# Expert routing on VectorE rewritten: second best as the maximum of seven others, group ranks by one difference and one compare, mask, rounding and packing fused

## What was changed

In `groups` the best and second best of each group of eight were found by two trees of pairwise maxima and minima; now one tree gives the best, the seven losers of its comparisons are kept side by side in a wider `top`, and one reduction takes their maximum. The rank of a group was the number of groups that are greater, plus the equal ones ahead of it (four instructions on 256 columns); now one subtraction and one compare with a table of 0 and a tiny negative number, which decides ties. Threshold and mask product become one instruction. In `slots` the two instructions of a rounding (add a large number, subtract it) become one, and in `rows_of_slots` three instructions of the packing of row numbers become two.

```diff
+TIE = -1.2e-38
+PAGES4 = SLOTS - G_ROWS
...
-        top = sb("top", [P, S, NG, 8])
+        top = sb("top", [P, S, NG, 11])
...
-        gm = sb("gm", [P, S, NG])
...
-            c.link(g.memset(before[:, :, :], 1.0))
+            c.link(g.memset(before[:, :, :], TIE))
...
-                c.step(v.tensor_tensor(hi, all8[:, :, 0:4], all8[:, :, 4:8], ALU.max))
-                c.link(v.tensor_tensor(lo, all8[:, :, 0:4], all8[:, :, 4:8], ALU.min))
-                c.step(v.tensor_tensor(mid, hi[:, :, 0:2], hi[:, :, 2:4], ALU.min))
-                c.step(v.tensor_tensor(lo2, lo[:, :, 0:2], lo[:, :, 2:4], ALU.max))
-                c.link(v.tensor_tensor(hi2, hi[:, :, 0:2], hi[:, :, 2:4], ALU.max))
-                c.link(v.tensor_tensor(lo2, lo2, mid, ALU.max))
-                c.step(v.tensor_tensor(mid[:, :, 0:1], hi2[:, :, 0:1], hi2[:, :, 1:2], ALU.min))
-                c.step(v.tensor_tensor(mid[:, :, 1:2], lo2[:, :, 0:1], lo2[:, :, 1:2], ALU.max))
-                c.link(v.tensor_tensor(hi[:, :, 0:1], hi2[:, :, 0:1], hi2[:, :, 1:2], ALU.max))
-                c.link(v.tensor_tensor(lo[:, :, 0:1], mid[:, :, 0:1], mid[:, :, 1:2], ALU.max))
-                c.link(v.tensor_tensor(gs[:, :, :], top[:, :, :, 0], top[:, :, :, 4], ALU.add))
-
-                other = gs[:, :, :].unsqueeze(2).to_broadcast([P, S, NG, NG])
-                own_g = gs[:, :, :].unsqueeze(3).to_broadcast([P, S, NG, NG])
-                c.step(v.tensor_tensor(gt[:, :, :, :], other, own_g, ALU.is_gt))
-                c.link(v.tensor_tensor(ge[:, :, :, :], other, own_g, ALU.is_equal))
-                c.link(v.tensor_tensor(ge[:, :, :, :].rearrange("p s g k -> p s (g k)"),
-                                       ge[:, :, :, :].rearrange("p s g k -> p s (g k)"),
+                tops = top[:, :, :, :].rearrange("p s g k -> p (s g) k")
+                pairs = ge[:, :, :, :].rearrange("p s g k -> p (s g) k")
+                c.step(v.tensor_tensor(tops[:, :, 4:8], all8[:, :, 0:4], all8[:, :, 4:8], ALU.min))
+                c.link(v.tensor_tensor(tops[:, :, 0:4], all8[:, :, 0:4], all8[:, :, 4:8], ALU.max))
+                c.step(v.tensor_tensor(tops[:, :, 8:10], tops[:, :, 0:2], tops[:, :, 2:4], ALU.min))
+                c.link(v.tensor_tensor(pairs[:, :, 0:2], tops[:, :, 0:2], tops[:, :, 2:4], ALU.max))
+                c.step(v.tensor_tensor(tops[:, :, 10:11], pairs[:, :, 0:1], pairs[:, :, 1:2], ALU.min))
+                c.link(v.tensor_tensor(pairs[:, :, 2:3], pairs[:, :, 0:1], pairs[:, :, 1:2], ALU.max))
+                c.link(v.tensor_reduce(pairs[:, :, 3:4], tops[:, :, 4:11], AX.X, ALU.max))
+                c.link(v.tensor_tensor(gs[:, :, :], ge[:, :, :, 2], ge[:, :, :, 3], ALU.add))
+
+                c.link(v.tensor_tensor(gt[:, :, :, :], gs[:, :, :].unsqueeze(2).to_broadcast([P, S, NG, NG]),
+                                       gs[:, :, :].unsqueeze(3).to_broadcast([P, S, NG, NG]), ALU.subtract))
+                c.link(v.tensor_tensor(gt[:, :, :, :].rearrange("p s g k -> p s (g k)"),
+                                       gt[:, :, :, :].rearrange("p s g k -> p s (g k)"),
                                        before[:, :, :].rearrange("p g k -> p (g k)").unsqueeze(1)
-                                       .to_broadcast([P, S, NG * NG]), ALU.mult))
-                c.link(v.tensor_tensor(gt[:, :, :, :], gt[:, :, :, :], ge[:, :, :, :], ALU.add))
+                                       .to_broadcast([P, S, NG * NG]), ALU.is_gt))
                 c.link(v.tensor_reduce(rank[:, :, :], gt[:, :, :, :], AX.X, ALU.add))
-                c.link(v.tensor_scalar(gm[:, :, :], rank[:, :, :], TOPG - 0.5, None, ALU.is_lt))
-                c.link(v.tensor_tensor(masked[:, :, :].rearrange("p s (g k) -> p s g k", g=NG), choice[:, :, :, :],
-                                       gm[:, :, :].unsqueeze(3).to_broadcast([P, S, NG, NE // NG]), ALU.mult))
+                c.link(v.scalar_tensor_tensor(out=masked[:, :, :].rearrange("p s (g k) -> p s g k", g=NG),
+                                              in0=rank[:, :, :].unsqueeze(3).to_broadcast([P, S, NG, NE // NG]),
+                                              scalar=TOPG - 0.5, in1=choice[:, :, :, :], op0=ALU.is_lt, op1=ALU.mult))
...
-                c.link(v.tensor_scalar(pages[:, old, :], filled[:, old, :], ROUND, None, ALU.add))
-                c.link(v.tensor_scalar(pages[:, old, :], pages[:, old, :], ROUND, None, ALU.subtract))
+                c.link(v.tensor_scalar(pages[:, old, :], filled[:, old, :], ROUND, ROUND, ALU.add, ALU.subtract))
...
-                c.step(v.tensor_scalar(at[:, :], at[:, :], 9, 9, ALU.logical_shift_right, ALU.logical_shift_left))
-                c.link(v.tensor_tensor(at_hi[:, :], at_hi[:, :], at_lo[:, :], ALU.bitwise_or))
-                v.tensor_tensor(rows8[:, m * S * 8:(m + 1) * S * 8], at_hi[:, :], at[:, :], ALU.bitwise_or)\
+                c.link(v.scalar_tensor_tensor(out=at_hi[:, :], in0=at[:, :], scalar=PAGES4, in1=at_hi[:, :],
+                                              op0=ALU.bitwise_and, op1=ALU.bitwise_or))
+                v.tensor_tensor(rows8[:, m * S * 8:(m + 1) * S * 8], at_hi[:, :], at_lo[:, :], ALU.bitwise_or)\
                     .then_inc(rows_ready, 1)
```

## The program it belongs to

```python
scores = jax.nn.sigmoid(x @ gate_w.T)                     # T x 64
scores_for_choice = scores + gate_bias[None, :]
grp = scores_for_choice.reshape(T, NG, E // NG)           # 8 groups of 8 experts
group_scores = jnp.sum(jax.lax.top_k(grp, 2)[0], axis=-1) # best + second best of each group
_, gidx = jax.lax.top_k(group_scores, TOPK_GROUP)         # the 4 best groups
gmask = jnp.zeros((T, NG)).at[jnp.arange(T)[:, None], gidx].set(1.0)
emask = jnp.repeat(gmask, E // NG, axis=1)
masked = jnp.where(emask > 0, scores_for_choice, 0.0)
_, topk_idx = jax.lax.top_k(masked, TOP_K)                # the 8 experts
topk_w = jnp.take_along_axis(scores, topk_idx, axis=1)
topk_w = topk_w / (jnp.sum(topk_w, axis=-1, keepdims=True) + 1e-20) * ROUTED_SCALE
...
out = routed + shared     # each expert: silu(x @ gw.T) * (x @ uw.T) @ dw.T
```

## The kernel as it stood

| | |
|---|---|
| Median of three runs | 531.34 us (530.83 to 531.69) |
| Span of the profiled execution | 531.3 us |
| Busy: TensorE / VectorE / ScalarE / GpSimd | 430.2 / 364.2 / 270.4 / 304.3 us |
| Chain that ended last, share by engine | PE 55%, DVE 23%, DMA 9%, ACT 7%, issue 4%, GpSimd 1% |

### Its profile

How to read it: one execution, slowest core, us unless ns; L and a number is a source line. 1 busy time by engine, 2 the same in 40 slices (tenths; PEclk the granted TensorE clock), 3 DMA queues, 4 the chain that set the end, 5 groups by cost and what they waited for, 6 DMA issues and landing times.

```text
span 531.3 us, 12132 instructions
## 1 busy us (share of the span) xinstructions
PE 430.2 (81%) x3688; PEld 350.7 (66%) x3689; DVE 364.2 (69%) x1008; ACT 270.4 (51%) x483; POOL 304.3 (57%) x364
## 2 busy tenths in 40 slices
PE   5494898999988894947438689999999999999930
PEld 2242845874676354837137679999999999997520
DVE  5887255686689898964954935888666666666742
ACT  5882466458635662024115457777656566663200
POOL 8830220023120077777777777877777775777774
PEclk9699589859975898667657989999999999999975
DMA  8239939858892149489582546767777776754142
GB/s 199 48 129 221 257 123 295 109 177 309 229 273 15 41 127 231 88 224 332 170 257 83 156 149 221 232 209 236 217 227 230 226 229 211 228 174 153 43 113 55
DMA packets 107996, 96.20 MB, mean 181 GB/s; under 512 B 34482, under 2 KB 82866, under 8 KB 107954
## 3 DMA queue, kind: packets, MB, share of 16 engines
q1 hardware_dynamic: 94290, 61.95, 43.7%
q0 software_dynamic: 12800, 33.57, 19.2%
q10 hardware_dynamic: 864, 0.14, 0.2%
HBM read 44.25 MB, written 51.38 MB: 180 GB/s over the span
## 4 chain that ended last, share of the span: by engine, by line
PE 55%; DVE 23%; DMA 9%; ACT 7%; issue 4%; SPq 1%; POOL 1%; POOLq 0%; DVEq 0%
PE bank L646 14%; PE bank L666 10%; PE bank L627 5%; PE bank L657 5%; PE bank L1753 4%; DMA yin<-y_rows 2%; PE bank L1733 2%; DMA vbd<-slot_rows,rows 2%; PE bank L1811 2%; DMA y_rows<-mix 1%; PE bank L1821 1%; DVE x L543 1%; DMA kbd<-k_strips 1%; DVE wall L1105 1%; PE bank L1795 1%
## 5 line engine op out<-in xcount | busy, mean ns | idle before, releaser
L99 POOL DMA_INDIRECT slot_rows<-xn,rows x128 | 130.9, 1023 | 70.1 <-issue 38.1
L427 POOL DMA_INDIRECT vbd<-slot_rows,rows x128 | 127.7, 997 | 43.9 <-issue 30.8
L646 PE MATMUL bank<-wall,amp 128*128 x512 | 90.9, 322 | 7.1 <-DVE sh_hid L512 4.3
L646 PEld LDWEIGHTS bank<-wall,amp 128*128 128x128 f32 x512 | 79.5, 196 | 8.5 <-issue 8.3
L924 POOL DMA_DIRECT2D slot_rows<-pos x32 | 17.4, 561 | 91.2 <-ACT wall L1530 56.9
L512 DVE TENSOR_TENSOR sh_hid<-ex,bank 128x176 f32<-128x176 f32 x128 | 42.5, 336 | 37.6 <-ACT ex L447 30.8
L666 PE MATMUL bank<-wall,amp 88*128 x512 | 67.7, 275 | 0.5 <-DVE qs L518 0.5
L666 PEld LDWEIGHTS bank<-wall,amp 88*128 88x128 f32 x512 | 62.4, 192 | 1.3 <-issue 1.2
L438 ACT ACTIVATE amp<-bank 128x512 f32<-128x512 f32 x64 | 38.1, 596 | 32.8 <-PE bank L627 32.8
L447 ACT ACTIVATE ex<-bank 128x176 f32<-128x176 f32 x128 | 40.5, 317 | 24.0 <-PE bank L646 22.8
L1753 PEld LDWEIGHTS bank<-qs,kbd 128*32 128x32 f32 x1024 | 47.0, 208 | 8.4 <-DMA kbd<-k_strips 5.4
(11 more groups left out here) (273 smaller groups left out, 711.4 us busy)
## 6 DMA issues: line engine op xcount, KB each, us to landing
slot_rows<-pos POOLq DMA_DIRECT2D x32, 512.0 KB, 5.7
kbd<-slot_rows SPq DMA_DIRECT2D x64, 256.0 KB
slot_rows<-qs SPq DMA_DIRECT2D x64, 256.0 KB
wall<-in_wpack SPq DMA_DIRECT2D x22, 256.0 KB
q_strips<-wall SPq DMA_DIRECT2D x16, 256.0 KB
qs<-q_strips SPq DMA_DIRECT2D x16, 256.0 KB
k_strips<-wall SPq DMA_DIRECT2D x8, 256.0 KB, 3.5
kbd<-k_strips SPq DMA_DIRECT2D x16, 128.0 KB, 6.5
```

What stands on the lines that cost most here:

```text
L99: g.indirect_dma_start(out=slots_d[m // 2][:, :], out_offset=at_k, in_=xn2[:, i, :], in_offset=None)\
L427: nc.gpsimd.indirect_dma_start(out=back[:, m % BACK, :], out_offset=None, in_=slots_d[q // 2][:, :], in_offset=at_k).then_inc(back_in[m % ...
L646: ins = t.matmul(bank[bk + n // 2][:, n % 2 * 2 * NI:(n % 2 + 1) * 2 * NI], slot_xT[:, r4 % 2, n * P:(n + 1) * P], up_cols[:, :, bass.ds(a ...
```

## Expected

The prediction took the chain of waits through four routings in VectorE's in-order queue as the bound. 2.3 + 1.4 + 1.4 + 1.7 = 6.8 us, less about 1 us lost, gave 5.9 us off: 525.4 us, range 523.0 to 528.6 us.

## Timing with the edit

The kernel now needs 1.2% less time.

The kernel after took 524.79 us (median of 6 runs, 523.55 to 527.54) against 531.36 us for the kernel before (median of 6, 529.07 to 534.22): ratio 0.9878, 95% interval 0.9846 to 0.991, so 6.5 us faster (interval 4.8 to 8.2 us, worked out as the ratio times 531.36). The prediction was 525.4 us.

The account below looks back on a forecast made before the run.

Parts of the forecast that it names:

- The price of the instructions: Second routing's group mask: 0.46 us per chained 256-column instruction, 0.13 to 0.25 us per small one; 1.4 us saved.
- Where the gain lies: Group mask in the second routing: finding the two best from 2.3 to 1.9 us, the instructions behind from 2.8 to 1.8 us.
- The first routing: First routing's mask, 7.6 us before, saves 2.0 us; with rounding and packing, about 0.3 us more, 2.3 us.
- The loss at the first expert step: TensorE's first slot transposes: about 1 us wait for slots, GpSimd's writes coming 2.3 us forward, VectorE's side 5.1 us.
- The tail: GpSimd's final gathers, after a 4.46 us wait for VectorE, can follow by about 6 us and shouldn't hold the gain back.
- The way to a slower kernel: Strided reduction and two-broadcast compare cost several times their neighbours, shifted indirect writes meet weight loads: 533 us; chance of slower 0.02.

## Review

### Why the prediction was right, and which of its steps were not

**The cause.** The kernel is 6.5 us faster (ratio 0.9878, interval 0.9846 to 0.991) because the routing of each of the four chunks stands on the chain of waits in VectorE's in-order queue and is shorter now. From the start of the group mask to the search for the eight best it took 7.72, 5.25, 7.56 and 5.74 us in the four routings before, and 5.18, 3.88, 6.01 and 4.38 us after: 6.8 us less in all, as the differences are 2.54, 1.37, 1.55 and 1.36 us. (The third and fourth times are longer because unchanged instructions of other work stand between the mask and the search. In one of six profiles, with the first routing old, the chain went beside the second routing; in the other five all four are on it.) With three neutral instructions added behind each new mask (7.46, 5.30, 7.47 and 5.77 us) the kernel was within 0.2% of the old time again (ratio 0.9981, 0.9954 to 1.0009). That is the proof; the profiles alone only show that the instructions are shorter. The other kernels follow the same line: where the four masks together were 2.3, 4.7, 4.6 and 0.3 us shorter than before in the profile (new first routing alone, the other three alone, new ranks and mask alone, time put back), the timed runs were 2.6, 4.6, 4.8 and 1.0 us faster.

**The price of the instructions: right.** The prediction took 1.4 us off an undisturbed mask of 5.1 us, 0.46 us for each chained instruction on 256 columns. The trace after shows 1.37 us and steps of 0.45 to 0.46 us. The chained instructions last 0.42 us and then let the next begin; two unchained ones on 256 columns stood 0.34 us apart before (205.97 and 206.31 us). The Trainium skill's page "Vector Engine (DVE) Microarchitecture Reference", section "Measured stream behaviour on trn2", gives 1.0417 ns a column and about 75 ns an instruction after queue overlap; as an estimate that is 342 ns for 256 columns, and the trace agrees for the unchained pair. The page's figures were measured on 32-bit integers; here the type is f32. The removed instructions of 32 and 64 columns cost about 0.25 us each where they waited for the one ahead and 0.13 to 0.15 us where they didn't, so most of it doesn't depend on columns (a waiting one on 256 columns costs 0.46 us), which is why eight in place of eleven, with a reduction of 224 columns among them, still gained 0.34 us.

**Where the gain lies: right.** The prediction read the second part, four instructions in place of seven, as the larger one (1.0 of 1.4 us). With that part alone new in all four routings the kernel had 4.8 of the 6.5 us (ratio 0.9909, 0.9877 to 0.994).

**The first routing: right within what single profiles can tell.** The prediction scaled 1.4 us by 7.6/5.2 to 2.0 us, and 2.3 us with rounding and packing. In the queue 2.5 us were gained in this pair of profiles, and 0.3 us by rounding (one step of 0.23 us less) and packing (0.1 us less). Over four profiles the old first mask took 7.24 and 7.72 us and the new one 5.18 and 5.50 us, so 1.7 to 2.5 us, and 2.0 us lies among them. Run alone, the new first routing made the kernel 2.6 us faster (ratio 0.9952, 0.9924 to 0.998), the other three alone 4.6 us (0.9914, 0.9883 to 0.9944), where the prediction had 4.5 us.

**The loss at the first expert step: wrong.** The prediction let about 1 us of its 6.8 us be lost: GpSimd's back-to-back indirect writes would bring the first slots only 2.3 us forward, VectorE's side of the first slot transposes would come 5.1 us forward, and TensorE would wait. TensorE waited for no slot. After, the load of the slots was issued at 267.06 us and the transposes began at 272.39 us, 5.3 us later, directly behind those of the normalised tokens, as they did before (271.17 and 276.25 us). The gap between the two sides, 2.8 us in the prediction, didn't open: the load came 4.1 us forward, the transposes of the normalised tokens 3.9 us (275.34 to 271.48 us). The writes weren't even back to back any more: GpSimd waited 1.22 us for the second chunk's row numbers, where before it went on after its usual 0.30 us. With the old first routing and three new ones the load was issued at 266.28 us and the transposes began at 271.46 us, again without a wait, but in that execution the writes too had started 2.5 us earlier than before (182.25 against 184.70 us), so it is no test of late writes. The slack between load and use was never measured when the 1 us was written down; it was guessed. The landing of these loads isn't recorded. An estimate from the 3.4 us that another load of 256 KB on the same queue took a few us ahead of them leaves 1.7 us of slack before and 1.9 us after, so a gap of the predicted size could have cost a wait; it is the gap that was wrong. Without this step the sum is 6.8 us. The measured 6.5 us has an interval of 4.8 to 8.2 us, so the time itself doesn't tell 5.9 from 6.8 us: that the number came out near in spite of a wrong step is within the noise.

**The tail: right.** GpSimd's gathers run back to back behind a last wait for VectorE's additions. It was 4.46 us before and is 3.83 us after, so GpSimd still is the one that waits, and the end of the span moves with TensorE's expert steps: from the writing of the second half's tile columns to the end it took 222.6 us before and 222.3 us after.

**The way to a slower kernel: it didn't come.** The strided reduction and the compares with broadcast operands cost 0.39 and 0.42 us, what their neighbours cost.

**A reading that the runs refused.** Set side by side, the two profiles say that the first routing's gain was lost again: it was 4.6 us ahead when the first row numbers were written and 1.3 us ahead at the second routing, and TensorE's matmuls between them stood at 1.2 GHz for about 7 us where before the stretch lasted about 3.5 us. The loss is real in that pair, but most of it isn't a property of the change. From the start of the first to the start of the fourth of four pairs of matmuls on 512 columns it took 5.1 us there after (174.49 to 179.62 us) and 2.7 us before (178.13 to 180.78 us). Other kernels with an old or lengthened first routing showed the same long stretch (2.05 us for a pair that took 1.1 us in the profile before), and in 12 timed runs the new first routing alone made the kernel 2.6 us faster (1.1 to 4.0 us), so a partial loss stays possible and a total one doesn't. It was the profile before that had an unusually short stretch, the only one of six. What decides in one execution when the clock rises there is left open.

### What to carry to other kernels

When a short sequence of small dependent instructions stands on the chain in an in-order queue, count instructions before columns: here 0.46 us for each dependent one on 256 columns and still 0.25 us for each on 32 or 64. So a fused compare and product, a difference compared once in place of two compares, or a reduction over values kept side by side pays; here it arrived in full within the intervals. Prove such a cause by putting the same time back with neutral instructions; it costs one short edit and needs no assumption about the rest. Don't take a loss off the sum for a second queue that might hold the gain back unless the rows show how long its product lies ready before it is used.

### What was not expected of the hardware

- The same instructions took up to twice as long in the first routing as in the second: the addition on 256 columns in the old ranks 0.85 us against 0.42 us, and the new mask 0.69 us against 0.42 us. The traces say when. In all six profiles the 45 two-source instructions on 256 columns that lay inside a run of TensorE's small matmuls (128 to a run, each with a weight load and 16 columns), wholly or for nine tenths of their time, took 0.52 to 1.08 us, and the 249 that lay outside every such run took 0.40 to 0.48 us. In the kernel before, VectorE:

```profile
165.39 0.85 DVE L1192 TENSOR_TENSOR gt<-gt,ge 128x256 f32<-128x256 f32 x1
...
167.07 0.43 DVE L1195 TENSOR_TENSOR masked<-choice,gm 128x256 f32<-128x256 f32 x1
...
222.00 1.08 DVE L1267 TENSOR_TENSOR gt<-gt,jump 128x256 f32<-128x256 f32 x1
...
223.12 0.68 DVE L1269 TENSOR_TENSOR pos<-pos,gt 128x256 f32<-128x256 f32 x1
```

  and TensorE:

```profile
160.66 6.05 PE L1753 MATMUL bank<-qs,kbd 128*32 128x16 f32 x128
166.64 3.78 PE L1733 MATMUL bank<-wall 128*128 128x512 f32 x4
...
221.25 5.68 PE L1753 MATMUL bank<-qs,kbd 128*32 128x16 f32 x128
```

  A busy TensorE alone doesn't do it: at 167.07 us it was as busy, with matmuls on 512 columns. Nor is ScalarE needed, which was idle from 222.93 to 226.97 us, nor GpSimd, which was idle throughout the first routing. This is coincidence in time; no run moved the small matmuls away, and whether the recording of so many short instructions has a part in it wasn't tested either.
- Between two executions of nearly the same program TensorE's stretch at 1.2 GHz at the same place lasted about 3.5 or 7 us, worth about 2.5 us of TensorE's time there. And the first routing, ahead of which nothing was changed, began between 158.00 and 159.88 us in the six profiles. Differences of that size between single profiles say nothing; the timed runs do.
